# The tail's matmuls with the adjacency and its folds, each as two with 64 stationary columns

**Profiler page.** The page is one execution under the profiler, slowest core; times in us unless marked ns, Lnnn a source line. Parts: engine busy times, 40 slices in busy tenths (PEclk is TensorE's granted clock), DMA queues, the critical chain, the costliest instruction groups (busy, mean ns, idle before and its releaser), DMA issues.

```text
span 320.1 us, 5821 instructions
## 1 busy us (share of the span) xinstructions
PE 286.5 (90%) x2023; PEld 147.6 (46%) x2030; DVE 203.2 (63%) x592; ACT 224.7 (70%) x273; POOL 160.8 (50%) x219
## 2 busy tenths in 40 slices
PE   7998695979889999999799999689889999999990
PEld 3752221211214333332123333175579988988880
DVE  4829879689973575554856996835356566652334
ACT  2359768698996999999969999543656674344312
POOL 6126767878797658710699200001144468565241
PEclk9589989789997999999979999957999999999997
DMA  6601869696948611853100000000000011001113
GB/s 208 203 2 49 158 106 90 74 136 101 114 96 101 142 25 50 151 55 84 45 2 0 2 1 2 1 0 1 2 0 2 0 35 35 22 19 26 36 35 72
DMA packets 24742, 18.28 MB, mean 57 GB/s; under 512 B 19814, under 2 KB 21302, under 8 KB 24710
## 3 DMA queue, kind: packets, MB, share of 16 engines
q1 hardware_dynamic: 21430, 11.35, 19.8%
q0 software_dynamic: 2928, 6.00, 11.5%
q10 hardware_dynamic: 352, 0.53, 0.5%
HBM read 13.76 MB, written 2.10 MB: 50 GB/s over the span
## 4 chain that ended last, share of the span: by engine, by line
PE 56%; POOL 17%; issue 9%; DVE 7%; ACT 6%; DMA 3%; ACTq 0%; POOLq 0%; DVEq 0%
PE Z L664 41%; PE PM L664 11%; POOL V L1598 11%; PE PTPf L664 3%; DVE PR L1327 2%; DMA V<-in_vx,idx 2%; ACT h L483 1%; ACT t L479 1%; ACT V L543 1%; DMA V<-in_vx 1%; PE PTPf L787 1%; POOL D L371 1%; ACT y L489 1%; POOL BUF L391 1%; POOL BUF L393 1%
## 5 line engine op out<-in xcount | busy, mean ns | idle before, releaser
L1598 POOL DMA_INDIRECT V<-in_vx,idx x61 | 61.5, 1008 | 24.7 <-issue 17.2
L1327 DVE SCALAR_TENSOR_TENSOR PR<-y,PR 128x128 f32<-128x128 f32 (+5 forms) x83 | 52.5, 641 | 32.5 <-ACT y L489 31.2
L489 ACT ACTIVATE y<-Z 128x1024 f32<-128x1024 f32 x44 | 45.5, 1033 | 10.0 <-PE Z L664 10.0
L473 ACT ACTIVATE e<-Z 128x1024 f32<-128x1024 f32 x44 | 45.2, 1027 | 10.0 <-PE Z L664 10.0
L664 PE MATMUL Z<-e,cw 64*64 64x512 f32 x352 | 50.7, 647 | 1.2 <-ACT t L479 1.2
L664 PE MATMUL Z<-h,cw 64*64 64x512 f32 x352 | 50.3, 643 | 0.0
L479 ACT ACTIVATE t<-Z 128x1024 f32<-128x1024 f32 x44 | 45.5, 1034 | 3.6 <-PE Z L664 3.3
L483 ACT ACTIVATE h<-t 128x1024 f32<-128x1024 f32 x44 | 46.8, 1063 | 0.1
L1643 POOL TENSOR_TENSOR junk<-junk,X 128x512 f32<-128x512 f32 x7 | 8.9, 1268 | 70.5 <-DVE junk L1366 70.5
L664 PE MATMUL Z<-PT,cq 99*128 99x512 bf16 x88 | 28.1, 402 | 6.5 <-DVE PT L1075 6.3
L1051 DVE MAX8 SRT<-V 128x8 f32<-128x128 f32 x93 | 21.6, 276 | 12.9 <-DMA V<-in_vx,idx 12.8
(11 more groups left out here) (201 smaller groups left out, 460.1 us busy)
## 6 DMA issues: line engine op xcount, KB each, us to landing
LT<-in_at SPq DMA_DIRECT2D x8, 512.0 KB, 4.3
PR<-in_at SPq DMA_DIRECT2D x8, 256.0 KB, 6.5
X<-V SPq DMA_DIRECT2D x122, 16.0 KB
out_y<-X SPq DMA_DIRECT2D x7, 256.0 KB, 2.6
V<-in_vx,idx POOLq DMA_INDIRECT x61, 4.7
cw<-in_c_w ACTq DMA_DIRECT2D x1, 417.5 KB, 3.8
cq<-in_c_q SPq DMA_DIRECT2D x1, 288.0 KB, 5.0
cl<-in_c_l SPq DMA_DIRECT2D x1, 288.0 KB, 3.2
```

The lines of the kernel that those rows point to most:

```text
L473: nc.scalar.activation(e[:, k, :], Z0[:, :], ACT.Exp).then_inc(S["s_e"], 1)
L489: nc.scalar.activation(y[:, k, :], z[:, :], ACT.Exp).then_inc(S["s_y"], 1)
L1327: ins = V_.scalar_tensor_tensor(dst, src, 1.0, dst, ALU.add, ALU.mult)
L1598: G.indirect_dma_start(V[:, a, :], None, vx_r, bass.IndirectOffsetOnAxis(ap=idx[:, a - FIX:a - FIX + 1], axis=0))\
```

**Old kernel.**

- device time, median of 3 runs: 321.33 us
- the profiled execution's own time: 321.9 us
- its span: 320.1 us
- TensorE busy, matmuls: 286.5 us (90%)
- TensorE busy, weight loads: 147.6 us (46%)
- VectorE, ScalarE, GpSimd busy: 203.2, 224.7, 160.8 us
- mean granted TensorE clock: 0.934

**Task.**

```python
def _L0_gnn_ref(x, distances, W1, b1, W2, b2):
    ...
    e_k = jnp.exp(-GAMMA * (distances[..., None] - centers) ** 2)
    h = ssp(jnp.einsum('bijk,kf->bijf', e_k, W1) + b1)
    w_l = ssp(jnp.einsum('bijf,fg->bijg', h, W2) + b2)
    return jnp.sum(x[:, :, None, :] * w_l, axis=2)

def _L1_gnn_ref(inputs, graph, weight, bias):
    ...
    L = _get_laplacian(graph)            # eye - d * graph * d
    mul_l = _cheb_polynomials(L, K_ORDERS)   # T0..T3
    res = jnp.einsum('kbnm,bmc->kbnc', mul_l, inputs)
    out = jnp.einsum('kbnc,kco->bno', res, weight[:, 0])
    return out + bias

x = _layernorm(x + _L0_gnn_ref(x, adj, ...), axis=-1)
x = _layernorm(x + _L1_gnn_ref(x, adj, ...), axis=-1)
```

**Modification.** Two matmuls of 64 stationary columns for one of 128.

Each matmul of `fold` and of the three products had a stationary operand of 128 rows and 128 columns and moved 64 columns through it. Now there are two matmuls, each with one half of the stationary columns, which write the lower and the upper 64 partitions of the same output. What is moved, and the order of graphs, stay as they were.

```diff
                     for b in range(GR):
-                        last = mm(QF[:, b, :], LB[:, g % LOGBUFS, b, :], twice)
+                        for half in (slice(0, 64), slice(64, 128)):
+                            last = mm(QF[half, b, :], LB[:, g % LOGBUFS, b, half], twice)
                     last.then_inc(S["fold"], 1)
...
                     for b in range(lo, hi):
-                        last = mm(o[:, b, :], LT[:, GR * g + b, :], what[:, b, :])
+                        for half in (slice(0, 64), slice(64, 128)):
+                            last = mm(o[half, b, :], LT[:, GR * g + b, half], what[:, b, :])
                     return last
```

**Effect.** New time over old: 0.954, so faster.

| | before | after |
|---|---|---|
| device time, median | 321.88 us | 307.34 us |
| ratio to before, 95% interval | | 0.954 (0.950 to 0.958) |
| the profiled execution's span | 320.1 us | 306.2 us |
| TensorE busy, matmuls | 286.5 us | 259.2 us |
| GpSimd busy | 160.8 us | 164.3 us |

The account below looks back on a forecast made before the run. The prediction took TensorE alone to set the tail's pace, 10.72 us a group. Saving 2.1 us in each of seven groups and some 1 us at the end, 16 us together, gave 305.5 us, range 296 to 318.

Parts of the forecast that it names:

- TensorE alone set the pace of the tail before: In the tail, the chain of waits stays on TensorE without a break from group to group, every 10.72 us.
- every group to be 10.72 us: Tail groups before the change: 10.72 us each, 1.93 in the fold, 7.77 in three products and two weighings.
- a pair takes 64 ns and a stretch 1.05 us: Fold and products: a pair's spacing follows its moved columns, 64 ns against 121; a stretch falls from 1.93 to 1.05 us.
- 28 were forecast: TensorE in the tail: four stretches a group save 3.5 us of 10.72, eight groups 28 us.
- way to the other side: Fold and products: loads or issuing set a pair's spacing, 127 ns, 3 us more, 324.5 us; chance of slower 0.10.
- seven groups shrink by 2.1 us each, to 8.6: Tail: groups of about 8.6 us instead of 10.72, so 2.1 us less in each of seven.
- a floor from the busy time of single engines: Tail: a group needs 7.4 us of VectorE, about what TensorE would then need.
- waits from product to sum to product and from weighing to copy: Tail: these chains lose the work that hid them; groups expected at about 8.6 us, no separate size given.
- the end brings some 1 us: At the kernel's end: some 1 us saved besides the seven groups.

**Why the kernel became faster by 14 us, and not by the 27 us that TensorE saves.**

**The main cause.** A matmul of 128 stationary and 64 moved columns became two of 64 stationary columns in different halves of the array, and in alternation these run side by side: 16 records took 1.93 us, the 32 that replace them 0.98, or 1.29 ahead of a weighing. With the same small matmuls in an order in which neighbours use the same half, 32 records took 1.83 us, ahead of a weighing too, and the kernel 315.41 us, against 307.34 in alternation and 321.9 before. So of the 14.6 us between these some 8.1 come from running side by side, and some 6.5 from the smaller blocks; that the latter pay because stretches of one shape run into each other is read from rows and not tested by itself.

**That TensorE alone set the pace of the tail before: right.** With GpSimd's division cut from 128 to 2 columns in the kernel before, the time stayed (ratio 0.998, 0.994 to 1.002). With the folds alone halved a group went from 10.73 to 9.87 us, though the kernel gained 4.1 us where 6.6 were expected, which stays open. The forecast also took every group to be 10.72 us; only three of seven were (10.73, 10.72 and 10.73), the others took 13.05, 9.76, 9.71 and 8.58, 73.28 in all where seven of 10.72 make 75.04.

**That a pair takes 64 ns and a stretch 1.05 us, by the moved columns: right in size.** A stretch takes 0.98 us (61 ns a pair) where another of its shape follows, 1.29 ahead of a weighing, and TensorE's busy time fell by 27.3 us where 28 were forecast. The forecast's way to the other side, 127 ns a pair from loads or issue, did not come: the transposes, with the same 64-column loads, needed that time for their 128 moved columns.

The Trainium skill, TensorEngine Tiling (Array Packing), section Key Properties, says that different tiles can load weights and multiply in parallel, and that a change of the tiling mode drains the engine. The trace agrees with the first: 31 ns a record in alternating halves (40 ahead of a weighing) against 57 in the same half. For the drain there is only a sign: product, transposes, fold and product took 5.73 us with one shape and the halves in turn, 6.67 with two shapes, and no run separates a drain from the smaller blocks. The Trainium skill, TensorE: Matmul & The Clock Gate, section LDWEIGHTS (loading the stationary operand), gives a load in ns as its columns divided by 1.2; an estimate from it is 107 ns for 128 columns. That comes near the 121 ns a record of the old stretch, in which the weight loads were busy for 1.85 of 1.90 us.

**That seven groups shrink by 2.1 us each, to 8.6: this step was mis-sized.** They shrank by 1.42 us on average (73.28 to 63.32 us in all): 8.56 and 8.49 us came where the forecast put them, but the three after them took 9.67, 9.65 and 9.33. The forecast took a floor from the busy time of single engines, VectorE's 7.4 us a group, and added waits from product to sum to product and from weighing to copy. Those were not what held the three long groups. That was a round over three engines: VectorE's add of the counts, GpSimd's multiply, and back to the next add either over VectorE and ScalarE's 2.0 us logarithm (9.67 us) or over GpSimd's other work with its 2.44 us division (9.65 us). No engine on it is full; GpSimd is busy 7.86 of 10 us. Each round alone was shortened: with the division cut to 2 of 128 columns the kernel took 304.5 us, with the logarithms of the last three groups cut so 304.8, and with both 300.9, with groups of 7.24 to 7.95 us. The two together so held up some 6.4 us. In these three groups running side by side brings nothing over the halves in turn, where they took 9.68, 9.46 and 9.46 us; it pays ahead of the first product, in the other groups and in the last one.

**That the end brings some 1 us: right in size, but no step of the forecast leads to it.** The last group is 2.55 us shorter on TensorE, and what follows TensorE's last matmul is 1.4 us longer (7.96 to 9.36 us). VectorE takes the last result only behind the sum of squares of the group before, and these squares wait for the bias that GpSimd adds; from the product that starts this (it ends at 307.19 and 293.16 us) to the end of the kernel it is 12.9 us before and 13.0 after.

**What the forecast did not have:** 3.2 us ahead of the first product. In both profiled executions most of the first two folds ran at a granted clock of 0.50 (1.2 GHz); they took 3.02 and 3.52 us and now take 1.98 each, and the third went from 2.00 to 1.15. This and the mis-sized groups make up for each other in part. That 305.5 came so near 307.34 is luck to that extent.

**What to carry to other kernels.**

Where a float32 matmul has 128 stationary columns and moves only 64, look at the weight loads: here they were busy for 1.85 of 1.90 us, and two halves into the lower and the upper partitions, in alternation, brought the stretch from 1.93 to 0.98 us, or 1.29 ahead of a weighing. Count the stage's other limits by rounds, not by busy shares: follow one buffer from its write through every engine back to the next write, since a round of 9.65 us held groups in which no engine was busy for more than 7.9 us in 10. When two rounds are nearly as long, cutting one shows little: here either cut brought 2.5 to 2.8 us and both together 6.4. Cut both before judging.

**What the runs showed of the hardware that was not expected.**

An operation of VectorE with both inputs in SBUF was held up beside GpSimd's work. The multiply of 128x8 (`rsq`) took 0.16 to 0.17 us seven times from 225 us on before, and up to 0.87 us after, where the shorter groups brought it beside GpSimd's work; in turn GpSimd's add of the bias took 1.80 us instead of 1.27. The timelines of VectorE and of GpSimd in the kernel after (start us, us, what) show both:

```profile
263.69 1.04 POOL L1653 TENSOR_TENSOR SRT<-SRT,dinv 128x512 f32<-128x512 f32 x1
264.81 1.80 POOL L1661 TENSOR_TENSOR SRT<-SRT,cl 128x512 f32<-128x512 f32 x1
```

```profile
263.89 0.87 DVE L1391 TENSOR_TENSOR rsq<-rs,sq 128x8 f32<-128x8 f32 x1
264.79 0.69 DVE L1394 TENSOR_TENSOR h<-PT,rsq 128x512 f32<-128x512 f32 x1
```

The 128x8 multiply ends at 264.76, as GpSimd's operation before does (264.73), and GpSimd's next one is 0.5 us longer beside VectorE's 0.69 us. The Trainium skill, SBUF — State Buffer, section Who interferes with whom, says that a VectorE instruction with two SBUF inputs contends with a GpSimd instruction that reads SBUF; the trace agrees. GpSimd's 0.5 us stand in the round of 9.65 us. So an engine made faster moved two others into each other's way.
